# The last layer of a graph network: storing rows early, gathering during the statistics, and a second product in output order

### What is the reference?

```python
for l in range(L):                                   # L = 5
    agg = segment_sum(h[src], dst, N)                # 25,000 edges
    z = h + agg
    z = relu(bn(z @ W1[l] + b1[l], g1[l], be1[l])) @ W2[l] + b2[l]
    z = bn(z, g2[l], be2[l])                         # mean and variance over all 50,000 rows
    if l < L - 1: z = relu(z)
    h = z
return x + h
```

### Which lines change?

`build` calls `gin_last` instead of `gin_second` for the last layer. In the last `gin_first` every first product is also transposed back to rows and stored beside x in `XZ`; the load rings are two deep in place of three and the ring of plain products three in place of four. `gin_last` normalises and multiplies for the statistics alone and stores no rows; GpSimd gathers the first 16 output windows meanwhile. `finish` gathers the other 82 windows into a ring of 24, transposes the gathered first products, normalises them, makes the second product again with output rows on the partitions, then scales, shifts, adds x and stores. The removed body of the old `finish` is cut from the diff, since it is printed above.

```diff
--- before.py
+++ after.py
@@ -159,7 +159,10 @@
         for k in range(a["L3_gnn_W1"].shape[0]):
             gin_first(nc, m, k)
             batch_norm(nc, m, a["L3_gnn_g1"], a["L3_gnn_be1"], None, k)
-            gin_second(nc, m, k)
+            if k < a["L3_gnn_W1"].shape[0] - 1:
+                gin_second(nc, m, k)
+            else:
+                gin_last(nc, m, k)
             batch_norm(nc, m, a["L3_gnn_g2"], a["L3_gnn_be2"], a["L3_gnn_b2"], k)
         finish(nc, m)
@@ -1652,14 +1655,18 @@
     t = lambda k: tile(m, EW + k)
-    own, pln, g = [t(0), t(1), t(16)], [t(2), t(3), t(17)], [jview(t(4 + k)) for k in range(3)]
-    na, hs, hp, zp = t(7), [t(8), t(9)], [t(10), t(11)], [t(12), t(13), t(14), t(15)]
+    last = layer == m.a["L3_gnn_W1"].shape[0] - 1
+    RO, RZ = (2, 3) if last else (3, 4)
+    zre, zrp = [t(16), t(17)], [t(15), t(18)]
+    own, pln, g = [t(0), t(1), t(16)][:RO], [t(2), t(3), t(17)][:RO], [jview(t(4 + k)) for k in range(3)]
+    na, hs, hp, zp = t(7), [t(8), t(9)], [t(10), t(11)], [t(12), t(13), t(14), t(15)][:RZ]
     bG, bO, bP, bZ, bQ = m.ps[0:2], m.ps[4], m.ps[5], m.ps[6], m.ps[7]
     sc = [m.ps[2][:], m.ps[3][:]]
     b = m.sm[0]
-    names = "w ld0 ld1 ld2 lp0 lp1 lp2 g0 g1 g2 to tp tg gn sc na hn hs hp pz pq ze zp be bp st0 st1 st2 st3"
+    names = "w ld0 ld1 ld2 lp0 lp1 lp2 g0 g1 g2 to tp tg gn sc na hn hs hp pz pq ze zp be bp st0 st1 st2 st3 be_t bp_t re rp sre0 sre1 srp0 srp1"
     with semaphores(nc, "gin1", names) as s, nc.Block() as block:
         ld, lp, got = ([s[f"{n}{k}"] for k in range(3)] for n in ("ld", "lp", "g"))
+        sre, srp = [s["sre0"], s["sre1"]], [s["srp0"], s["srp1"]]
         st = [s[f"st{k}"] for k in range(4)]
         summand, mine = (s["gn"], s["hn"]) if layer else (s["tg"], s["to"])
@@ -1671,20 +1678,36 @@
             def store(w):
                 c = J * parts(EW + w)
                 sp.wait_ge(s["zp"], w + 1)
-                sp.dma_start(m.Z1[w * P:(w + 1) * P, 0:c], zp[w % 4][:, 0:c]).then_inc(st[w % 4], 16)
+                sp.dma_start(m.Z1[w * P:(w + 1) * P, 0:c], zp[w % RZ][:, 0:c]).then_inc(st[w % RZ], 16)
+            def store_rows(w):
+                p = parts(EW + w)
+                sp.wait_ge(s["rp"], w + 1)
+                sp.dma_start(quads(m.XZ[:, P:2 * P], (EW + w) * WIN, p), jview(zrp[w % 2], p)).then_inc(srp[w % 2], 16)
+                sp.wait_ge(s["re"], w + 1)
+                sp.dma_start(quads(m.XZ[:, P:2 * P], w * WIN), jview(zre[w % 2])).then_inc(sre[w % 2], 16)
             for w in range(EW):
-                u, p = w % 3, parts(EW + w)
-                after(sp, s["to"], w - 2)
+                u, p = w % RO, parts(EW + w)
+                after(sp, s["to"], w - RO + 1)
                 sp.dma_start(jview(own[u]), quads(m.HA, w * WIN)).then_inc(ld[u], 16)
-                after(sp, s["tp"], w - 2)
+                after(sp, s["tp"], w - RO + 1)
                 sp.dma_start(jview(pln[u], p), quads(m.HA, (EW + w) * WIN, p)).then_inc(lp[u], 16)
                 if w >= 3:
                     store(w - 3)
+                if last and w >= 4:
+                    store_rows(w - 4)
             for w in range(EW - 3, EW):
                 store(w)
-            for u in range(4):
-                sp.wait_ge(st[u], 16 * len(range(u, EW, 4)))
+                if last:
+                    store_rows(w - 1)
+            if last:
+                store_rows(EW - 1)
+                for u in range(2):
+                    sp.wait_ge(sre[u], 16 * len(range(u, EW, 2)))
+                    sp.wait_ge(srp[u], 16 * len(range(u, EW, 2)))
+            for u in range(RZ):
+                sp.wait_ge(st[u], 16 * len(range(u, EW, RZ)))
         @block.gpsimd
         def _(pool):
@@ -1699,33 +1722,56 @@
             def plain_product(w):
                 c = J * parts(EW + w)
                 pe.wait_ge(s["hp"], w + 1)
-                after(pe, s["zp"], w)
+                after(pe, s["rp"] if last else s["zp"], w)
                 nc.tensor.matmul(bQ[:, 0:c], m.w_sb[:], hp[w % 2][:, 0:c], start=True, stop=True).then_inc(s["pq"], 1)
             def product(w):
                 pe.wait_ge(s["hs"], w + 1)
-                after(pe, s["ze"], w)
+                after(pe, s["re"] if last else s["ze"], w)
                 nc.tensor.matmul(bZ[:], m.w_sb[:], hs[w % 2], start=True, stop=True).then_inc(s["pz"], 1)
-            for w in range(EW + 2):
+            def plain_back(w):
+                p = parts(EW + w)
+                pe.wait_ge(s["zp"], w + 1)
+                for j in range(J):
+                    x = nc.tensor.transpose(bQ[:p, j * P:(j + 1) * P], zp[w % RZ][:, j * p:(j + 1) * p], m.ident[:])
+                x.then_inc(s["bp_t"], 1)
+            def back(w):
+                pe.wait_ge(s["ze"], w + 1)
+                transpose4(nc, bZ, tile(m, w), m.ident).then_inc(s["be_t"], 1)
+            def products(w):
                 if 1 <= w <= EW:
                     plain_product(w - 1)
-                if w >= 2:
+                if 2 <= w < EW + 2:
                     product(w - 2)
+            for w in range(EW + 3 if last else EW + 2):
+                if not last:
+                    products(w)
+                elif 2 <= w < EW + 2:
+                    plain_back(w - 2)
+                if last and w >= 3:
+                    back(w - 3)
                 if w >= EW:
+                    if last:
+                        products(w)
                     continue
-                u, p = w % 3, parts(EW + w)
-                pe.wait_ge(lp[u], 16 * (w // 3 + 1))
+                u, p = w % RO, parts(EW + w)
+                pe.wait_ge(lp[u], 16 * (w // RO + 1))
                 after(pe, s["hp"], w)
                 transpose4(nc, bP, pln[u], m.ident, p).then_inc(s["tp"], 1)
-                pe.wait_ge(got[u], 16 * J * (w // 3 + 1))
+                pe.wait_ge(got[w % 3], 16 * J * (w // 3 + 1))
                 after(pe, s["sc"], w - 1)
                 for j in range(J):
-                    x = nc.tensor.transpose(bG[w % 2][:, j * P:(j + 1) * P], g[u][:, j, :], m.ident[:])
+                    x = nc.tensor.transpose(bG[w % 2][:, j * P:(j + 1) * P], g[w % 3][:, j, :], m.ident[:])
                 x.then_inc(s["tg"], 1)
-                pe.wait_ge(ld[u], 16 * (w // 3 + 1))
+                pe.wait_ge(ld[u], 16 * (w // RO + 1))
                 after(pe, s["hs"], w)
                 transpose4(nc, bO, own[u], m.ident).then_inc(s["to"], 1)
+                if last:
+                    products(w)
         @block.scalar
         def _(act):
@@ -1736,6 +1782,13 @@
                     nc.scalar.activation(out, x, ACT.Relu, bias=m.shift[:], scale=m.scale[:]).then_inc(sem, 1)
                 else:
                     nc.scalar.activation(out, x, ACT.Copy).then_inc(sem, 1)
+            def summands(w):
+                if w < EW and layer:
+                    act.wait_ge(s["tg"], w + 1)
+                    normal(bG[w % 2][:], bG[w % 2][:], s["gn"])
+                    act.wait_ge(s["to"], w + 1)
+                    normal(bO[:], bO[:], s["hn"])
             for w in range(EW + 2):
                 if w < EW:
@@ -1743,21 +1796,25 @@
                     act.wait_ge(s["tp"], w + 1)
                     after(act, s["pq"], w - 1)
                     normal(hp[u][:, 0:c], bP[:, 0:c], s["hp"])
+                if last and 2 <= w:
+                    k, p = w - 2, parts(EW + w - 2)
+                    act.wait_ge(s["bp_t"], k + 1)
+                    after(act, srp[k % 2], 16 * (k // 2))
+                    nc.scalar.activation(zrp[k % 2][:p], bQ[:p], ACT.Copy).then_inc(s["rp"], 1)
+                if last:
+                    summands(w)
                 if 1 <= w <= EW:
                     k, c = w - 1, J * parts(EW + w - 1)
                     act.wait_ge(s["pq"], k + 1)
-                    after(act, st[k % 4], 16 * (k // 4))
-                    after(act, s["bp"], k - 3)
-                    nc.scalar.activation(zp[k % 4][:, 0:c], bQ[:, 0:c], ACT.Identity, bias=b[:, 0:1]).then_inc(s["zp"], 1)
+                    after(act, st[k % RZ], 16 * (k // RZ))
+                    after(act, s["bp"], k - RZ + 1)
+                    nc.scalar.activation(zp[k % RZ][:, 0:c], bQ[:, 0:c], ACT.Identity, bias=b[:, 0:1]).then_inc(s["zp"], 1)
                 if w >= 2:
                     k = w - 2
                     act.wait_ge(s["pz"], k + 1)
                     nc.scalar.activation(tile(m, k), bZ[:], ACT.Identity, bias=b[:, 0:1]).then_inc(s["ze"], 1)
-                if w < EW and layer:
-                    act.wait_ge(s["tg"], w + 1)
-                    normal(bG[u][:], bG[u][:], s["gn"])
-                    act.wait_ge(s["to"], w + 1)
-                    normal(bO[:], bO[:], s["hn"])
+                if not last:
+                    summands(w)
         @block.vector
         def _(v):
@@ -1770,7 +1827,7 @@
                 if 2 <= w < EW + 2:
                     k, c = w - 2, J * parts(EW + w - 2)
```

(121 more changed lines are left out.)

### What did one profiled run look like?

One profiled execution on the slowest core, in us unless ns is written; L12 is line 12 of the kernel. 1 busy time (PEld: TensorE's weight loads), 2 busy tenths in 40 slices (PEclk: granted clock), 3 DMA queues, 4 the chain that ended last, 5 costly groups with the idle time before them and its releaser, 6 DMA issues. The chain is left out here.

```text
span 6649.6 us, 80509 instructions
## 1 busy us (share of the span) xinstructions
PE 4588.7 (69%) x21855; PEld 2868.4 (43%) x21855; DVE 4912.7 (74%) x10887; ACT 3027.8 (46%) x6119; POOL 3264.0 (49%) x3345
## 2 busy tenths in 40 slices
PE   3665478866697888945998996686876877767000
PEld 1433366745443433423776664354443544434000
DVE  8997677889767567687556987787877878778443
ACT  2333244444444434445333553386766867667000
POOL 3434676754471643702554444617256172460777
PEclk7756699988898989977999998999988999889555
DMA  4644398889753535545445776676665766668444
GB/s 158 193 161 140 95 288 267 263 258 290 228 156 95 155 105 145 153 124 169 151 151 184 248 246 193 184 261 206 217 220 180 257 207 217 220 182 239 152 152 145
DMA packets 1092817, 1272.52 MB, mean 191 GB/s; under 512 B 138249, under 2 KB 696326, under 8 KB 1092053
## 3 DMA queue, kind: packets, MB, share of 16 engines
q1 hardware_dynamic: 825262, 841.06, 38.9%
q0 software_dynamic: 119168, 259.73, 15.3%
q10 hardware_dynamic: 147946, 166.58, 7.0%
HBM read 751.05 MB, written 525.91 MB: 192 GB/s over the span
## 5 line engine op out<-in xcount | busy, mean ns | idle before, releaser
L828 POOL DMA_INDIRECT pool<-HA,src x1568 | 1519.4, 969 | 1681.5 <-POOLq L55 1080.7
L88 PE MATMUL ps<-ident,pool 128*128 128x128 f32 (+1 forms) x5684 | 895.9, 287 | 626.1 <-DVE pool L1786 245.4
L88 PEld LDWEIGHTS ps<-ident,pool 128*128 128x128 f32 (+1 forms) x5684 | 685.7, 147 | 1169.0 <-issue 873.5
L835 DVE TENSOR_TENSOR_SCAN ps<-keep,ps 128x512 f32<-128x512 bf16 x392 | 506.4, 1292 | 530.3 <-ACT ps L1736 271.5
L464 ACT ACTIVATE pool<-pool,wide 128x128 f32<-128x128 f32 x1568 | 627.0, 480 | 241.8 <-DVE wide L456 232.1
L828 POOL DMA_INDIRECT pool<-HB,src x392 | 407.6, 1040 | 465.5 <-PE ps L1473 175.2
L828 POOL DMA_INDIRECT pool<-HC,src_c x392 | 380.4, 970 | 418.7 <-POOLq L55 299.8
L1908 PE MATMUL ps<-pool,w_sb 128*128 128x512 f32 x980 | 518.7, 613 | 60.0 <-DMA w_sb<-in_L_gnn_W_dram 46.7
L1953 POOL DMA_INDIRECT pool<-XZ,perm x392 | 388.3, 990 | 297.4 <-PEq L1941 178.2
L1524 DVE TENSOR_TENSOR pool<-pool,ps 128x512 f32<-128x512 f32 x392 | 266.7, 681 | 257.2 <-PE ps L1436 256.7
L1444 PE MATMUL ps<-pool 128*128 128x512 f32 x784 | 403.6, 597 | 31.4 <-DVE pool L835 31.4
(11 more groups left out here) (314 smaller groups left out, 10663.9 us busy)
## 6 DMA issues: line engine op xcount, KB each, us to landing
pool<-HA SPq DMA_DIRECT2D x728, 256.0 KB, 2.7
HA<-pool SPq DMA_DIRECT2D x388, 256.0 KB, 2.7
HA<-pool ACTq DMA_DIRECT2D x340, 256.0 KB, 2.9
Z<-pool SPq DMA_DIRECT2D x240, 256.0 KB
pool<-Z SPq DMA_DIRECT2D x240, 256.0 KB
XH<-pool SPq DMA_DIRECT2D x97, 512.0 KB, 3.8
pool<-XH SPq DMA_DIRECT2D x194, 256.0 KB, 5.2
HB<-pool ACTq DMA_DIRECT2D x194, 256.0 KB, 3.2
```

The source lines that it names most:

```text
L88: t = nc.tensor.transpose(out[:, j * p:(j + 1) * p], tile[:p, j * P:(j + 1) * P], ident[:p, :p])
L828: pool.indirect_dma_start(out=out[:, j, :], out_offset=None, in_=table, in_offset=bass.IndirectOffsetOnAxis(ap=cols[:, w * J + j:w * J + j ...
L835: return nc.vector.tensor_tensor_scan(out, m.keep[:, w * WIN:(w + 1) * WIN], x, 0.0 if before is None else before[:, WIN - 1:WIN], ALU.mul ...
```

### How long did it take before?

| what | us |
|---|---|
| median of 3 runs | 6643.06 (6639.2 to 6646.01) |
| the profiled execution, its own time | 6651.31 |
| its span in the profile | 6649.6 |
| last `gin_first` | about 5712 to 5974 |
| last `gin_second` | about 5980 to 6124 |
| `finish` | from 6132.89 to the end |

### What did the forecast say?

GpSimd's gathers were to bound the output stage and TensorE's product the statistics stage, with first-product windows at 6.4 us. Terms: 80 + 36 - 51, 65 us less, 6578 us, shifted to 6585 us for contention; range 6545 to 6635 us.

### What happened to the run time?

The edit cost 1.5% of the run time.

The changed kernel takes 6747.08 us (median of 5 runs, 6738.08 to 6748.27), against 6643.06 us before (median of 5 runs as well, those of the table above among them, 6639.2 to 6646.01): a ratio of 1.0153, with a 95% interval of 1.0139 to 1.0166. It is slower by about 104 us. The profiled execution has a span of 6736.4 us, against 6649.6 us before.

The account below looks back on a forecast made before the run.

Parts of the forecast that it names:

- The output stage, forecast 80 us less: From 6133 us to the end, paced by GpSimd's gathers: about 84 us off, tail about 4 us longer.
- the gain from moving 64 gathers: Output stage: sixteen of 98 windows, at 5.2 us each, move into the statistics stage, taking about 84 us off.
- The statistics stage, forecast 36 us less: Last layer's statistics stage, 144 us before: bounded by TensorE's product at 1.06 us a window, about 108 us with fill.
- The first-product stage, forecast 6.4 us a window and 51 us more: Last layer's first-product stage, 262 us at 5.35 us a window: added transposes, copies and traffic make it 6.4 us.
- the single bank: First-product stage: product, bias, transposition back and copy go in turn through one bank; no size of its own.
- The forecast's way to a slower end: First-product stage waits and takes 8.0 us a window, 130 us more, giving 6657 us; chance of slower 0.08.
- late loads: First-product stage: waiting on loads that come late, with shallower load rings and six blocks a window; no separate size.

### Why was the prediction wrong?

**The main cause of the outcome.** The last first-product stage went from 270.2 to 485.0 us, since one VectorE copy stands too late in VectorE's order. It takes the rows of the edge windows, transposed back, out of the bank (one of the eight tiles into which TensorE writes) in which their product was made. The next product on TensorE needs this bank empty. The copy came behind the scan of a later window, the scan needs activations of ScalarE, these need TensorE's transposes of that window, and those stand behind the transposition back of the product just made. This is a closed loop over three engines. So copy, product, bias, transposes, activations, scan and three more instructions follow one another once per window, up to 9.96 us, while VectorE is busy 49% of the stage. With the copy alone moved to the head of VectorE's turn, the stage took 282.7 us and the kernel 6538.08 us, 1.6% faster than before.

**The output stage, forecast 80 us less.** About right: from the aggregation of the statistics on, the kernel took 454.2 us in place of 524.9, 70.7 less. GpSimd's gathers still set the pace, 328 of them after the barrier. They had a mean of 1.019 us in this stage, in place of the 0.990 us of before, and the end behind the last gather's issue grew from 9 to 12 us (estimates by the last gather's end, 6640.3 of 6649.6 us before, and 6724.6 of 6736.4 us after).

```profile
L2008 POOL DMA_INDIRECT pool<-XZ,perm x328 | 334.3, 1019 | 122.8 <-issue 99.6 <-POOLq L55 23.2
...
L2098 PE MATMUL ps<-ident,pool 128*128 128x128 f32 x392 | 91.5, 378 | 200.1 <-DMA pool<-XZ,perm 198.7 <-PEq L55 1.4
```

TensorE's new transposes of that stage waited 198.7 us for gathered rows, so the second product made again there hides behind the gathers, as argued. The term that was too high is the gain from moving 64 gathers: with their issue, the gathers took 507.5 us before and 433.9 us after, 73.6 us less in place of 84.

**The statistics stage, forecast 36 us less.** It gave 49.0 us. The forecast let the product on TensorE set the pace at 1.06 us a window, as it was before with transposes between the products. That was too high: now that they are gone, TensorE was busy 88.9 us for 98 windows, 0.91 us each. No run shows why it was faster. The 64 early gathers fitted beside it.

**The first-product stage, forecast 6.4 us a window and 51 us more.** This is the step that failed. The forecast summed what each engine gains, found that "Every engine then has 4 to 5 us", and added a margin for the shallow rings and the single bank. The sums were right for VectorE, busy 4.74 us a window in the stage, and ScalarE, 3.92 us. TensorE had 5.89 us, and 4.69 us with the copy first and the clock at 0.98. The window time did not come from them. For the chain through the one bank, the prediction named product, bias, transposition back and copy, but had only a margin of about 1 us for it, and did not ask what VectorE's copy stands behind in VectorE's own list. With the copy one instruction earlier, and nothing else changed, the stage took 451.3 us, right behind the scan 363.6 us, at the head of the turn 282.7 us, against 485.0 us as the change has it.

The forecast's way to a slower end had the place right, but its two causes, late loads and the single bank, were put at no more than 8.0 us a window, or 130 us, and held to be unlikely. Late loads had no part: the shallower rings put alone into the kernel before made 6647.78 us (ratio 1.0002), and the changed kernel without its row stores, with a DMA share of 0.36 in place of 0.54, kept a stage of 485.7 us. The single bank needs the copy's late place to be dear: with the same bank and the copy first, a window takes 5.27 us. The 51 us were then even too much: the stage of that variant is 12.5 us longer than before.

**TensorE's clock.** A part of the 215 us goes with a slower TensorE, and the forecast had no term for that. The granted clock of the stage fell from 0.90 to 0.84, but turns differ: from copy to copy, about one turn in six lasts 8.74 us at a granted clock of 1.00, and the others last up to 9.96 us at about 0.83. The product of an edge window shows both of the clock's levels:

```profile
5875.86 1.10 PE L1731 MATMUL ps<-pool,w_sb 128*128 128x512 f32 x2 [3.23 <-DVE pool L1843]
...
5884.60 2.04 PE L1731 MATMUL ps<-pool,w_sb 128*128 128x512 f32 x2 [3.23 <-DVE pool L1843]
```

The first ran at 2.4 GHz and the second at 1.2 GHz (granted clock 1.00 and 0.50), both behind the same wait of 3.23 us, so one wait alone doesn't settle the clock. Over the whole stage the two go together: the clock was 0.84 with waits of 3.23 us ahead of this product, 0.84 with the copy one instruction earlier and waits of 2.64 us, 0.97 with the copy right behind the scan and waits of 1.45 us, and 0.98 with the copy first and no such wait. The 44 turns from 5729.42 to 6155.31 us have a mean of 9.68 us, 0.94 us over a turn at full speed. So an estimate of the clock's part is 44 x 0.94, or 41 us. The other 174 us, by the same estimate, are the loop itself.

The Trainium skill states in "PSUM — Partial Sum Buffer", section "Engine vs sequencer instructions", that the queues of ScalarE, VectorE and GpSimd are strictly first in, first out. The trace agrees: the rows to be copied had been transposed back with the eight transposes that end at 5908.5 us, and the copy began only at 5913.44 us, behind the four VectorE instructions ahead of it. The Trainium skill says in "Perfetto Trace Analysis", section "Optimization Strategy", that the same gap repeating on an engine can mean that there isn't enough on-chip memory for the next tile. Here the same gap of 3.23 us in turn after turn went away with the same banks and buffers, by another order of the same instructions. Whether a second bank for this product would have done it too, no run shows.

### What carries over to other kernels?

When a bank or buffer with a single copy gains one more reader, write down the loop from that reader's release back to itself, through every engine's list in program order, and sum it from start to start; the window can't be shorter than that sum, however idle the engines are. Here the sum gave 6.96 us for the copy right behind the scan, and 6.97 us were measured. An instruction that frees what another engine waits for belongs at the head of its engine's turn, if its own input is there by then, ahead of work that nobody waits for, such as statistics. Here it was there: at the head of the turn the copy waited 3.2 us in the whole stage. Before giving up on a restructuring that lost time, look whether its loss is one misplaced instruction: here the idea was worth 1.6% and the order cost 3.1%.

### What did the runs show of the hardware?

The clock can change the price of an instruction within one stage: the same float32 product of 512 columns took 1.02 us without a wait ahead of it in the stage with a granted clock of 0.98, and from 1.10 to 2.04 us behind waits of 3.23 us in the stage at 0.84. VectorE's instructions overlap a little: recorded at 0.67 to 0.69 us each, they started 0.58 to 0.61 us apart, so three of them take 1.78 us and not 2.03. With the copy first, the stage moved 280 GB/s at a DMA share of 0.93 and it was only 12.5 us longer than before, when it moved 196 GB/s: six blocks of 256 KB a window fit beside GpSimd's gathers at 5.27 us a window.
